# One wide transposition of a unit's high and low probabilities in place of two

## What was changed

fhi and flo of one unit become the two halves of one row of 2048 float16 values, and one transposition, issued at the place of the former transposition of flo, turns both. Its target has three buffers, as before. What waited for either transposition (ScalarE before it overwrites fhi, GpSimd before it overwrites flo, TensorE before the products with the values) now waits for the one. The aliases that hold weights during the start are moved to the new tensors.

```diff
-        fhi = sb("fhi", [P, 2, N], F16)
-        flo = sb("flo", [P, 2, N], F16)
-        fhiT = sb("fhiT", [P, TURNED, NT, P], F16)
-        floT = sb("floT", [P, TURNED, NT, P], F16)
+        fpart = sb("fpart", [P, 2, 2, N], F16)
+        fhi, flo = fpart[:, :, 0, :], fpart[:, :, 1, :]
+        fpartT = sb("fpartT", [P, TURNED, 2, NT, P], F16)
...
-            def turn_hi(n):
-
-                wait(sp, f_hi, n + 1)
-                wait(sp, f_pv, n - TURNED + 1)
-                sp.dma_start_transpose(fhiT[:, n % TURNED, :, :], fhi[:, n % 2, :]).then_inc(hi_turned[n % TURNED], 16)
-
-            def turn_lo(n):
+            def turn(n):
 
                 wait(sp, f_lo, n + 1)
                 wait(sp, f_pv, n - TURNED + 1)
-                sp.dma_start_transpose(floT[:, n % TURNED, :, :], flo[:, n % 2, :]).then_inc(lo_turned[n % TURNED], 16)
+                sp.dma_start_transpose(fpartT[:, n % TURNED, :, :, :].rearrange("p a t n -> p (a t) n"),
+                                       fpart[:, n % 2, :, :].rearrange("p a n -> p (a n)")).then_inc(turned[n % TURNED], 16)
...
                 if t % 2 == 0 and in_units(n - 1):
-                    turn_lo(n - 1)
+                    turn(n - 1)
...
-                if t % 2 == 1 and in_units(n):
-                    turn_hi(n)
...
-                wait(pe, hi_turned[n % TURNED], 16 * (n // TURNED + 1))
-                wait(pe, lo_turned[n % TURNED], 16 * (n // TURNED + 1))
+                wait(pe, turned[n % TURNED], 16 * (n // TURNED + 1))
...
-                wait(act, hi_turned[(n - 2) % TURNED], 16 * ((n - 2) // TURNED + 1))
+                wait(act, turned[(n - 2) % TURNED], 16 * ((n - 2) // TURNED + 1))
...
-                    wait(pool, lo_turned[(n - 2) % TURNED], 16 * ((n - 2) // TURNED + 1))
+                    wait(pool, turned[(n - 2) % TURNED], 16 * ((n - 2) // TURNED + 1))
```

More of the change, by code:

```diff
@@ L132, in groupnorm_attention @@
             "p (s c) -> p s c", c=C) for i in range(2))
-        rows = fhiT[:, 0:2, :, :].rearrange("p a b n -> p (a b n)").bitcast(F32)
+        rows = fpartT[:, 0, :, :, :].rearrange("p a b n -> p (a b n)").bitcast(F32)
         gamma_r, beta_r = (rows[:, i * C:(i + 1) * C] for i in range(2))
@@ L137, in groupnorm_attention @@
         RING = 4
-        whi = fhi[:, :, :].rearrange("p a (b n) -> p (a b) n", n=C)
-        wlo = floT[:, 0:2, :, :].rearrange("p a b n -> p (a b n)").rearrange("p (a n) -> p a n", n=C)
+        whi = fpart[:, 0, :, :].rearrange("p a (b n) -> p (a b) n", n=C)
+        wlo = fpartT[:, 1, :, :, :].rearrange("p a b n -> p (a b n)").rearrange("p (a n) -> p a n", n=C)
         def bank(name):
@@ L188, in groupnorm_attention @@
             sem(n) for n in ("f_mm", "f_max", "f_shift", "f_hi", "f_exp", "f_lo", "f_pv"))
-        hi_turned = [sem(f"hi_turned{i}") for i in range(TURNED)]
-        lo_turned = [sem(f"lo_turned{i}") for i in range(TURNED)]
+        turned = [sem(f"turned{i}") for i in range(TURNED)]
         o_rec = sem("o_rec")
@@ L636, in unit_values @@
                     wait(pe, v_ready, 2 * g + 2)
-                wait(pe, hi_turned[n % TURNED], 16 * (n // TURNED + 1))
-                wait(pe, lo_turned[n % TURNED], 16 * (n // TURNED + 1))
+                wait(pe, turned[n % TURNED], 16 * (n // TURNED + 1))
                 for mt in range(NT):
-                    mm = weigh(O[QH][:, j * (D + 1):(j + 1) * (D + 1)], fhiT[:, n % TURNED, mt, :], floT[:, n % TURNED, mt, :],
+                    mm = weigh(O[QH][:, j * (D + 1):(j + 1) * (D + 1)], fpartT[:, n % TURNED, 0, mt, :], fpartT[:, n % TURNED, 1, mt, :],
                                vb[:, g % 2, mt, QH, :], j == 0 and mt == 0, mt == NT - 1)
```

## The program it belongs to

```
def reference(x, w_qkv, b_qkv, w_proj, b_proj, gamma, beta):   # x: (16, 512, 32, 32) float32
    xn = group_norm32(x, gamma, beta)                # 32 groups, eps 1e-6
    qkv = einsum('oc,bchw->bohw', w_qkv, xn) + b_qkv
    q, k, v = split(qkv, 3, axis=1)                  # 8 heads, d = 64, n = 1024
    attn = softmax(einsum('bhdn,bhdm->bhnm', q, k) * d ** -0.5)
    out = einsum('bhnm,bhdm->bhdn', attn, v)
    return x + einsum('oc,bchw->bohw', w_proj, out) + b_proj
```

## The kernel as it stood

| what | value |
|---|---|
| measured time, median of 3 | 3356.31 us (3354.09 to 3361.91) |
| profiled execution's own time | 3356.1 us |
| span of the profile | 3354.4 us |
| PE busy | 3257.4 us (97%) |
| ACT busy | 2765.9 us (82%) |
| POOL busy | 2547.6 us (76%) |
| DVE busy | 2301.5 us (69%) |
| DMA queue of the kernel | 1343072 packets, 506.19 MB, 79.7% of 16 engines' span |
| fhiT<-fhi, issue to landing | 512 times, median 3.2 us |
| floT<-flo, issue to landing | 512 times, median 3.5 us |
| fhi (L902) / flo (L1457, two per unit) | mean 1120 ns / 1167 ns |

### Its profile

One profiled execution on the slowest core, in us unless ns is written; L12 is line 12 of the kernel. 1 busy time (PEld: TensorE's weight loads), 2 busy tenths in 40 slices (PEclk: granted clock), 3 DMA queues, 4 the chain that ended last, 5 costly groups with the idle time before them and its releaser, 6 DMA issues.

```text
span 3354.4 us, 101099 instructions
## 1 busy us (share of the span) xinstructions
PE 3257.4 (97%) x40728; PEld 2047.7 (61%) x40728; DVE 2301.5 (69%) x4055; ACT 2765.9 (82%) x4100; POOL 2547.6 (76%) x2239
## 2 busy tenths in 40 slices
PE   4899999999999999999999999999999999999998
PEld 2456666666666666666666666666666666666665
DVE  7676776767676676776767767676776767766664
ACT  5788888888888888888888888888888888888886
POOL 5577777778777777777777777777777777777776
PEclk9999999999999999999999999999999999999999
DMA  4587878878898787887888798798887887887886
GB/s 126 95 149 140 163 149 164 162 144 168 152 156 163 149 166 149 163 155 155 164 155 160 147 167 159 147 170 149 163 157 154 161 155 162 149 154 145 142 154 131
DMA packets 1343538, 512.66 MB, mean 153 GB/s; under 512 B 1242464, under 2 KB 1291616, under 8 KB 1343072
## 3 DMA queue, kind: packets, MB, share of 16 engines
q1 hardware_dynamic: 1343072, 506.19, 79.7%
HBM read 69.74 MB, written 33.55 MB: 31 GB/s over the span
## 4 chain that ended last, share of the span: by engine, by line
PE 78%; DVE 6%; POOL 6%; ACT 5%; issue 2%; SPq 1%; DMA 1%; DVEq 0%; ACTq 0%
PE G L523 15%; PE F L602 11%; PE G L553 10%; PE G L651 8%; PE M L565 6%; PE O L608 6%; PE O L610 6%; PE O L609 6%; PE S L582 5%; PE S L583 5%; POOL flo L1457 3%; POOL plo L1450 2%; DVE mx L1102 2%; DVE fmx L1092 1%; ACT f L904 1%
## 5 line engine op out<-in xcount | busy, mean ns | idle before, releaser
L1457 POOL TENSOR_TENSOR flo<-f,fhi 128x512 f16<-128x512 f32 x1024 | 1172.8, 1167 | 420.2 <-ACT f L904 374.7
L1450 POOL TENSOR_TENSOR plo<-p,phi 128x512 f16<-128x512 f32 x1024 | 1201.2, 1175 | 331.3 <-ACT p L893 331.2
L1092 DVE TENSOR_REDUCE fmx<-F 128x1 f32<-128x1024 f32 x512 | 626.5, 1224 | 558.7 <-PE F L602 558.7
L1102 DVE TENSOR_REDUCE mx<-M 128x1 f32<-128x512 f32 x1016 | 698.3, 687 | 368.8 <-PE M L565 367.4
L893 ACT ACTIVATE phi<-S 128x512 f16<-128x512 f32 x1024 | 624.9, 610 | 351.3 <-PE S L583 351.1
L523 PE MATMUL G<-xh,wT 128*128 128x512 f16 x3072 | 761.4, 381 | 11.3 <-DVE xh L1066 11.3
L893 ACT ACTIVATE p<-S 128x512 f32<-128x512 f32 x1024 | 626.5, 612 | 0.0
L902 ACT ACTIVATE fhi<-F,fbias 128x1024 f16<-128x1024 f32 x512 | 573.7, 1120 | 16.7 <-DMA fhiT<-fhi 11.3
L904 ACT ACTIVATE f<-F,fbias 128x1024 f32<-128x1024 f32 x512 | 578.0, 1129 | 0.0
L602 PE MATMUL F<-qk 128*128 128x512 f16 x2048 | 526.2, 379 | 3.2 <-ACT f L904 2.1
L608 PE MATMUL O<-vb,phi 128*128 128x65 f16 x4096 | 477.3, 194 | 7.3 <-POOL plo L1450 6.5
(11 more groups left out here) (132 smaller groups left out, 5456.0 us busy)
## 6 DMA issues: line engine op xcount, KB each, us to landing
xin<-in_x_dram SPq DMA_DIRECT2D x64, 512.0 KB, 4.1
qk<-qkhi SPq DMA_DIRECT2D x256, 128.0 KB, 3.2
qk<-qkhi SPq DMA_DIRECT2D x512, 64.0 KB, 2.1
yb<-in_x_dram SPq DMA_DIRECT2D x60, 512.0 KB, 3.9
out_dram<-yb SPq DMA_DIRECT2D x60, 512.0 KB, 3.0
qk<-qklo SPq DMA_DIRECT2D x128, 128.0 KB, 3.0
qk<-qklo SPq DMA_DIRECT2D x256, 64.0 KB, 2.5
fhiT<-fhi SPq DMA_TRANSPOSE x512, 3.2
```

The costliest lines, as they stand in the source:

```text
L1092: nc.vector.tensor_reduce(fmx[:, n % 2:n % 2 + 1], F[:, :], AX.X, ALU.max, negate=True).then_inc(f_max, 1)
L1102: nc.vector.reduce_max(mx2[:, t, half:half + 1], bank[:, :], AX.X).then_inc(reduced, 1)
L1450: nc.gpsimd.tensor_tensor(plo[:, s % 2, :], p32[:, s % 2, :], phi[:, s % 2, :], ALU.subtract).then_inc(plo_done, 1)
L1457: lo = nc.gpsimd.tensor_tensor(flo[:, n % 2, cols], f32[:, cols], fhi[:, n % 2, cols], ALU.subtract)
```

## Timing with the edit

Change in run time: +1.6%.

The changed kernel takes 3412.78 us, median of four runs (3406.9 to 3414.64), against 3357.09 us (3354.09 to 3361.91) before: 55.7 us more, ratio 1.0162 with a 95% interval of 1.0144 to 1.0179. That is slower, and above the forecast range, which ended at 3372 us.

The account below looks back on a forecast made before the run. TensorE was taken as the bound; a gain of 8 us from its waits behind plo, with 1 to 2 us possibly lost at the end, went with a forecast of 3348 us, range 3322 to 3372 us.

Parts of the forecast that it names:

- The bound: TensorE, mid-run: busy 795.61 of 800 us, so about 4.4 us in 800, some 18 us over the units' stretch, idle.
- a margin of 2.6 us is left, so ScalarE should seldom wait: ScalarE's reuse of the fhi buffer: wide transposition lands at 1516.4, buffer wanted at 1519.0 us.
- the 5.5 us to landing: Wide transposition: 3.5 us plus about 2.0 us for some 1024 packets more, until it lands.
- The gain of 8 us: TensorE: a third of the 23.7 us it stands behind plo, won by less work in the SyncE queue.
- The issue time: SyncE queue: about 1.3 us for 2048 columns too, so 512 issues fewer save 670 us of queue work.
- The 1 to 2 us foreseen for the end: Very end of the run: the last unit's landing can cost 1 to 2 us.
- The case for a slower kernel: Full SyncE queue: issue 2.6 us, landing over 7 us, margin gone, 38 us lost, 3394 us; chance of slower 0.22.

Follow-up runs that it names:

- control: The changed kernel with the normalised x written over xin in place, freeing 4 KB of each partition, probabilities still in two buffers: 3431.99 us (1.0217).

## Afterwards

### Why the prediction was wrong

**The bound was right.** The prediction took TensorE as the engine that sets the time, with only 4.4 us idle in 800 in the middle of the run. It followed that there was little to win and that new stalls of its feeders could reach it; the second half was not drawn. They reached it in part: ScalarE waited 119 us more than before, and TensorE 33.5 us more for the bank that ScalarE empties.

**The step that failed: "a margin of 2.6 us is left, so ScalarE should seldom wait".** It put the issue of the wide transposition right at the end of flo, as in one stretch where the queue was free. In steps 2 to 8 of a pair the queue is not free. There the issue came 4.5 and 6.6 us after flo was ready, the transfer landed 5.45 us after its issue, and ScalarE waited 1.52 and 3.62 us. Over the run it waited 67 times, 130.1 us in all, against 13 times and 11.3 us before. The kernel before shows the missing term already, in the next pair of heads:

```profile
1532.40 2.27 POOL L1457 TENSOR_TENSOR flo<-f,fhi 128x512 f16<-128x512 f32 x2 [0.84 <-ACT f L904]
...
1539.92 1.25 SPq L406 DMA_TRANSPOSE floT<-flo  x1
...
1543.12 1.12 ACT L902 ACTIVATE fhi<-F,fbias 128x1024 f16<-128x1024 f32 x1
```

flo is ready at 1534.67 and its transposition issued at 1539.92, 5.3 us later. With the 5.5 us to landing that the prediction took, the buffer would come free at 1545.4, 2.3 us after ScalarE wanted it. Only GpSimd waited for this transposition then. In the fourth unit of a pair the delay was 6.3 us, median of the 64 pairs.

**The main cause** is that ScalarE's buffer for the high part is now released only by the transposition that also needs the low part, and that comes late in a queue full of other copies; ScalarE then empties the F banks late, and TensorE waits for them (35.6 us against 2.1). Three runs show it. The kernel before with that joint wait alone, both transpositions narrow and in their places, took 3393.97 us, 35.9 us more. The changed kernel with two of eight transpositions issued ahead of a few other issues took 3388.46 us, and lost about half of the excess. A third buffer, with the transposition as wide and as late as in the change, was 40.8 us faster than its control with two and brought TensorE's wait for F back to 1.8 us. The Trainium skill, "Perfetto Trace Analysis", section "DMA Optimizations", says that splitting DMAs into smaller chunks may let some of them start sooner. This case agrees on the waiting side: with a transposition of its own the high part's buffer cost ScalarE 11.3 us of waits, and 97.9 us once its release was tied to the low part's as well.

**The gain of 8 us was not there.** The prediction took a third of the 23.7 us that TensorE stands behind plo, the low part of the first head's exponentials that GpSimd writes, as the gain of a shorter queue. Those 23.7 us are of TensorE's weight loads, which overlap its matmuls; the matmuls waited only 6.5 us behind plo, and 5.0 us after the change. The row of the weight loads did fall, to 15.7 us, but it says nothing of the queue: with two narrow transpositions at the place of the wide one, which leave the number of issues as it was, it fell to 10.8 us in a kernel 127 us slower. GpSimd's 45.3 us of waits for a transposition vanished too, but they also vanished with the joint wait alone, in an unchanged queue. ScalarE then waits for that landing first, and GpSimd waits for ScalarE (491.2 us in that run and 522.2 us in the changed kernel, against 374.7 us).

**The issue time was mis-sized.** The prediction expected 1.3 us for 2048 columns as for 512 and 1024. It is 2.0 us at the median (1.3 to 3.8), which gives about 512 x (2 x 1.26 - 2.0) = 266 us of relief and not 670 us. All issues of the queue together took 2597.5 us before and 2399.6 us after, 198 us less. The 1024 issues of which 512 went are those of the units alone; the queue issued 2678 DMAs in all. Two narrow transpositions at the place of the wide one took 3485.26 us, 127 us more than before and 71 us more than the change, so the wide one does spare time at that place; it is too little to pay for the late release.

**The landing was estimated too long, and that did not save it.** It was taken as 5.5 us and is 4.5 us at the median; in the crowded stretch it is 5.45 and 5.69 us. One microsecond of landing matters less than 4.5 to 6.6 us of standing in the queue. The 1 to 2 us foreseen for the end did not come either: from the end of the last low part to the end of the span it is 17.5 us before and after.

**The case for a slower kernel named the path,** the margin used up where the queue also places keys and queries, but gave it 38 us, and it asked for an issue of 2.6 us and a landing of over 7 us. Neither was needed, since the place in the queue was enough.

**Open.** About 15 us of the 56 are in no single run. TensorE's wait for the maxima's copies, 8.8 us against 1.6, is probably a part of them: the wide issue stands ahead of these copies at the start of a pair. From the end of the low part until both copies were issued it took 2.7 us before, 3.6 us in the changed kernel, 4.1 us with two narrow issues there and 4.5 us when every unit's transposition was issued a step earlier (medians of the pairs), and TensorE's wait for the maxima was 1.6, 8.8, 27.9 and 54.6 us. The last of these kernels took 3455.82 us. Some 5.5 of the 56 us are the lower clock, which no run sets apart. The Trainium skill, "DMA: Bandwidth & Descriptors", section "Anatomy of one DMA — SWDGE (gpsimd) path", says that a semaphore wait happens on the issuing sequencer before the dispatch; the trace agrees for this queue, which in the changed kernel stood idle 319 times, 824.9 us in all, until GpSimd had written the low part to be turned. The three-buffer kernel without the room that the control made does not fit in the memory, so the third buffer by itself, without the control's extra time, was not measured.

### What to carry to other kernels

Before two transfers are merged, list what each one alone releases and how much time each waiter has: the merged one starts when the later input is ready and lands for all waiters at once. Measure the margin in the stretch where the issuing queue is fullest, not where it is free. A wait that can be seen on an engine with time to spare (here GpSimd, 45.3 us) is no measure of a gain: it can move to the engine ahead of it, as it did here, and the matmul rows of the engine that sets the time tell more.

### What the hardware showed

An SBUF to SBUF transposition holds the issuing queue for about 1.3 us with 512 or 1024 columns (1.27 and 1.33 us in two rows of the kernel before), but for 2.0 us at the median with 2048. The wide one is cheaper than two narrow ones all the same: 2.0 against 2.6 us in the queue, and 4.5 us to landing against 3.2 and 3.5 us each. With everything else in the same place, the DMA queue's time over the run was 2575 us with one wide transposition (75.5% of 3410.3 us) and 2646 us with two narrow ones (75.9% of 3486.3 us), and the kernels took 3412.78 and 3485.26 us.

Two of the new waits were followed by a lower clock. In the changed kernel TensorE stood 2.72 us for the F bank until 958.32 us, and soon after its granted clock was 0.50, at the lower of its two levels (1.2 and 2.4 GHz), for 3.4 us:

```profile
958.80:962.20 3.40, 3.40 (x31) 2.01 (x30) 1.79 (x3) 1.76 (x4) 2.92 (x3) 0.50 0.11 23
```

The same came at 2819.0 us, after 1.95 us of idle time; waits of 2.70 and 2.16 us elsewhere in the run were followed by none. The kernel before had no such stretch between 131 and 3353 us.
